# A four-layer graph kernel: the step to the next block of nodes taken out of phases of its own and into the passes

### Which function is being tuned?

```python
edge_index = jnp.stack([src, dst])
h = jnp.maximum(_layernorm(x, axis=-1), 0.0)
x = x + _L0_gnn_ref(h, edge_attr_32, src, dst, L0_gnn_W, L0_gnn_b)   # sum of [h[src], edge], then a product
h = jnp.maximum(_layernorm(x, axis=-1), 0.0)
x = x + _L1_gnn_ref(h, edge_attr_32, edge_index, ...)                # softmax over a node's edges
h = jnp.maximum(_layernorm(x, axis=-1), 0.0)
x = x + _L2_gnn_ref(h, edge_index, edge_weight, edge_weight_n2)      # weighted sum of h[src]
h = jnp.maximum(_layernorm(x, axis=-1), 0.0)
x = x + _L3_gnn_ref(h, edge_index, edge_type_8, ...)                 # attention with relations
return x
```

### What does the change do?

The phases named `_next` are gone. In the passes of layers 0, 1 and 3 the same four updates are done by GpSimd behind the end of its gathers, in the pass of layer 2 by VectorE, between the last stages of its pipeline and behind it. Each update waits only for the last reader of its tensor in the pass. `base` is loaded into registers eight batches at a time, hence `LAST_BASES_LOAD`.

```diff
+LAST_BASES_LOAD = N_BATCHES - UNROLL + 1
...
+        def next_places(eng, c):
+
+            c.do(eng.tensor_scalar(dst_rel[:, :], dst_rel[:, :], float(-WINDOW), None, ALU.add))
+            for t in range(2):
+                c.do(eng.tensor_copy(dst_pairs[:, :, t], dst_rel[:, :]))
+
+        def next_lane(eng, c):
+
+            c.do(eng.tensor_scalar(window_lane[:, :], window_lane[:, :], float(WINDOW), None, ALU.add))
+
+        def next_bases(eng, c):
+
+            c.do(eng.tensor_scalar(base[:, :], base[:, :], WINDOW, LAST_BASE, ALU.add, ALU.min))
+
         def windows_loop(name, sweep):
...
                 sweep()
-                with Phase(nc, name + "_next") as ph:
-                    s = ph.sem("set")
-                    block = ph.open()
-
-                    @block.vector
-                    def _(dve):
-                        c = Chain(dve, s)
-                        c.do(dve.tensor_single_scalar(dst_rel[:, :], dst_rel[:, :],
-                                                      float(-WINDOW), ALU.add))
-                        for t in range(2):
-                            c.do(dve.tensor_copy(dst_pairs[:, :, t], dst_rel[:, :]))
-
-                        c.do(dve.tensor_single_scalar(window_lane[:, :], window_lane[:, :],
-                                                      float(WINDOW), ALU.add))
-                        c.do(dve.tensor_scalar(base[:, :], base[:, :], WINDOW, LAST_BASE,
-                                               ALU.add, ALU.min))
...
@@ layer 0, GpSimd
                         end_gathers(pool)
+                        c = Chain(pool, s_next)
+                        pool.wait_ge(s_onehot, N_BATCHES)
+                        next_places(pool, c)
+                        next_lane(pool, c)
+                        pool.wait_ge(s_added, LAST_BASES_LOAD)
+                        next_bases(pool, c)
...
@@ layer 2, VectorE
-                        pipeline(dve, [(2, pick), (7, add), (2, fold), (3, plain)])
+                        c = Chain(dve, s_next)
+
+                        def places(b):
+                            if b.i is None and b.off == N_BATCHES - 1:
+                                done(dve, s_onehot, b)
+                                next_places(dve, c)
+                                next_lane(dve, c)
+                        pipeline(dve, [(2, pick), (7, add), (2, fold), (3, plain), (4, places)])
+                        next_bases(dve, c)
...
@@ layer 1, GpSimd
                         end_gathers(pool)
+                        c = Chain(pool, s_next)
+                        next_places(pool, c)
+                        pool.wait_ge(s_hot, N_BATCHES)
+                        next_lane(pool, c)
+                        pool.wait_ge(s_looked, LAST_BASES_LOAD)
+                        pool.wait_ge(s_den, LAST_BASES_LOAD)
+                        next_bases(pool, c)
...
```

More of the change, by code:

```diff
@@ L932, in sweep @@
                     s_edge = [ph.sem(f"edge{n}") for n in range(RING)]
-                    s_own, s_saved = ph.sem("own"), ph.sem("saved")
+                    s_own, s_saved, s_next = ph.sem("own"), ph.sem("saved"), ph.sem("next")
                     block = ph.open()
@@ L1079, in sweep @@
                     s_hot = [ph.sem(f"hot{n}") for n in range(2)]
+                    s_next = ph.sem("next")
                     block = ph.open()
@@ L1265, in sweep @@
                     s_spill = [ph.sem(f"spill{n}") for n in range(ROW_RING)]
-                    s_table, s_took, s_chain = (ph.sem(n) for n in ("table", "took", "chain"))
+                    s_table, s_took, s_chain, s_next = (
+                        ph.sem(n) for n in ("table", "took", "chain", "next"))
                     block = ph.open()
```

### What did one profiled run look like?

One profiled execution on the slowest core, in us unless ns is written; L12 is line 12 of the kernel. 1 busy time (PEld: TensorE's weight loads), 2 busy tenths in 40 slices (PEclk: granted clock), 3 DMA queues, 4 the chain that ended last, 5 costly groups with the idle time before them and its releaser, 6 DMA issues. The chain is left out here.

```text
span 7052.4 us, 137099 instructions
## 1 busy us (share of the span) xinstructions
PE 4337.8 (62%) x28783; PEld 2976.8 (42%) x28784; DVE 4231.9 (60%) x20788; ACT 3144.7 (45%) x10007; POOL 5164.6 (73%) x5918
## 2 busy tenths in 40 slices
PE   4333333333346656666656659898777777777774
PEld 3333333333343323333223337776455555555553
DVE  4333333333337666666666678888776666666666
ACT  1000000000014555555555548887466666666664
POOL 6777777777747777777777758886577777777774
PEclk6555555555567777766676679999777777777776
DMA  4333333333336666666666647775533333333331
GB/s 136 96 104 104 101 99 104 104 103 96 104 80 161 170 169 169 170 169 171 169 169 170 170 138 243 236 241 197 174 81 80 78 80 78 80 80 78 80 80 48
DMA packets 658227, 909.24 MB, mean 129 GB/s; under 512 B 141934, under 2 KB 424624, under 8 KB 657905
## 3 DMA queue, kind: packets, MB, share of 16 engines
q1 hardware_dynamic: 481126, 599.15, 27.2%
q0 software_dynamic: 175648, 308.58, 19.1%
q10 hardware_dynamic: 1357, 0.47, 0.0%
HBM read 697.55 MB, written 210.23 MB: 129 GB/s over the span
## 5 line engine op out<-in xcount | busy, mean ns | idle before, releaser
L792 POOL DMA_INDIRECT rows<-src_rows,idx_slots x1568 | 1500.8, 957 | 533.8 <-issue 477.1
L792 POOL DMA_INDIRECT rows<-node_rows,idx_slots x1568 | 1500.5, 957 | 505.1 <-issue 474.5
L792 POOL DMA_INDIRECT rows<-rel_rows,idx_slots x1568 | 1486.7, 948 | 510.6 <-issue 449.0
L1226 PE MATMUL bank<-onehot,ones 128*128 128x512 f32 x1568 | 1245.0, 889 | 10.4 <-ACT onehot L1235 10.4
L1235 ACT ACTIVATE onehot<-ident,fresh_slots 128x128 f32<-128x128 f32 x3136 | 989.3, 386 | 38.3 <-DVE fresh_slots L1362 33.6
L994 ACT ACTIVATE rows<-edge_in 128x128 f32<-128x128 f32 x392 | 120.4, 309 | 1806.8 <-PE bank L1014 1800.3
L1043 DVE TENSOR_TENSOR wide_room<-bank,wide_room 96x128 f32 x392 | 112.4, 287 | 1322.2 <-PE bank L1014 1321.9
L1323 PE MATMUL bank<-w_e,edge_in 128*128 128x256 f32 x784 | 402.7, 610 | 749.2 <-DVE onehots L871 719.5
L1014 PE MATMUL bank<-onehots,rows 128*96 128x128 f32 x1568 | 393.9, 433 | 590.8 <-issue 534.4
L1014 PE MATMUL bank<-onehot,rows 128*96 128x128 f32 x1568 | 386.5, 428 | 599.4 <-issue 319.4
L1306 ACT ACTIVATE onehot<-onehots,exp_bias 128x512 bf16<-128x512 f32 x392 | 283.0, 722 | 947.7 <-DVE max_by_chunk L1404 886.6
(11 more groups left out here) (278 smaller groups left out, 10084.6 us busy)
## 6 DMA issues: line engine op xcount, KB each, us to landing
edge_in<-dst_line SPq DMA_DIRECT2D x392, 256.0 KB
spill<-rows SPq DMA_DIRECT2D x392, 256.0 KB
rows<-spill SPq DMA_DIRECT2D x392, 256.0 KB, 3.1
hot_rows<-rows SPq DMA_DIRECT2D x98, 712.0 KB, 3.7
onehots<-hot_rows SPq DMA_DIRECT2D x98, 712.0 KB, 4.5
onehots<-src_low SPq DMA_DIRECT2D x98, 512.0 KB, 6.4
edge_in<-in_ea_l SPq DMA_DIRECT2D x98, 256.0 KB, 4.0
rows<-node_rows,idx_slots POOLq DMA_INDIRECT x1568
```

The costliest lines, as they stand in the source:

```text
L792: pool.indirect_dma_start(out=to[:, b.slot(ROW_RING), g, :], out_offset=None, in_=table, in_offset=bass.IndirectOffsetOnAxis(ap=idx_slots[ ...
L1226: return pe.matmul(bank, ones[:, :], diag[:, b.slot(2), :, :].rearrange("p g e -> p (g e)"), start=start, stop=True)
```

### What were the times without the change?

| | |
|---|---|
| median of 3 executions | 7049.03 us (7047.74 to 7056.94) |
| profiled execution: its own time | 7054.17 us |
| profiled execution: span | 7052.4 us |
| GpSimd (POOL) busy | 5164.6 us, 73% |
| TensorE matmul (PE) busy | 4337.8 us, 62% |
| VectorE (DVE) busy | 4231.9 us, 60% |
| ScalarE (ACT) busy | 3144.7 us, 45% |
| gathers, each layer of 0, 1, 3 | 1568 instructions of 0.95 us, about 1500 us busy and 510 us idle in between |
| phase "next", DVE's first instruction | at 2053.28, 4116.50, 4897.81 and 6988.70 us |

### Did it help?

The kernel needs nearly the same time, 0.18% more.

The changed kernel takes 7063.45 us, median of 40 executions (7051.6 to 7078.16), against 7050.57 us before (40 executions, 7041.12 to 7060.07). The ratio is 1.0018 with a 95% interval of 1.0013 to 1.0023: slower by about 12.7 us. The profiled execution has a span of 7067.3 us against 7052.4, 14.9 us more.

The account below looks back on a forecast made before the run. Passes were taken as set by the gathers' issue, with nothing overlapping at the barriers between them. Gains by layer, 0.1 + 4.5 + 3.4 + 4.5 = 12.5 us (0.18%), gave 7036.5 us, range 7027 to 7047.

Parts of the forecast that it names:

- the outcome held most likely: Whole kernel: a time within 0.2% of the one before, given a chance of 0.59.
- Each removed phase is worth about 4.5 us if the moved work hides: End of each pass: of 6.5 us without overlap in layer 0, some 2.0 us of barriers and loop end should remain.
- GpSimd needs about 6.5 us: GpSimd's updates: about 1.5 us for the first, 3.9 to 4.4 for two casts, 0.7 for the small ones, waits included.
- a gain of 0.1 us: Layer 0's end, nearly without drain: GpSimd ends 4 us behind the last add, next phase starts near 2057.9 instead of 2058.03.
- It ends before the drain: 4.5 us gained: Layers 1 and 3: idle GpSimd finishes its updates before the drain ends (some 14 us in layer 3), gaining 4.5 us each.
- way to slower: GpSimd's casts take 5 us, not 2, stretching VectorE's drains; shifted code slows the gathers' loop some 0.3%: 7065 us, chance 0.04.
- The passes themselves should stay as they are: Passes of all layers: their time is set by the gathers' issue, so the change should leave it unaltered.
- 3.4 us stay: Layer 2's end: VectorE's updates exceed its 2.5 us slack, the pass ends about 1.2 us later, leaving 3.4 of 4.6.

### Why was the prediction wrong?

Forecast was 12.5 us faster; measured was 12.7 us slower. The main cause is the engine to which the updates went. The removal of the four phases is worth 19 us (7032.66 us with the updates left out, against 7054.26 before, ratio 0.9973). The updates as placed take back some 21 us at the ends of the passes, and in the builds that have them on GpSimd in layer 0 layer 1's gathers cost another 11 us. With the same updates on VectorE behind its own last work, and still no phase, the kernel took 7046.84 us against 7054.26 before, ratio 0.9992 (0.9983 to 1.0001). That the loss came to lie within 0.2%, the outcome held most likely, is luck: the forecast had it as a gain.

**"Each removed phase is worth about 4.5 us if the moved work hides": right.** With the updates left out, each of the four ends, from a pass's last work to the next phase, is 4.6 to 5.0 us shorter.

**"GpSimd needs about 6.5 us": mis-sized.** It needs 10.07 us. The first update was costed as the copy of the same size, 1.49 us; it is an add of an immediate and takes 4.19 us, and took 4.19 with VectorE idle. The two small updates together take 1.75 us, of which that of the 392 bases is 1.53; 0.7 had been allowed. Only the two casts, 3.9 us, were as forecast. In layer 0, where GpSimd is last, this turns a gain of 0.1 us into a loss of 3.7. The Trainium skill, "GPSIMD Engine Reference", section "Engine selection", calls GpSimd roughly line-rate for elementwise work of one input. Here the update with an add isn't near that (4.19 us to VectorE's 0.98), so the measurement decides; the copy of the same size, 1.49 us, comes nearer, but VectorE has none of that size here to set beside it.

**"It ends before the drain: 4.5 us gained" in layers 1 and 3: wrong.** GpSimd does end before the drain, but the drain gets longer by its work. Beside it, VectorE's short instructions stalled, most of them with two inputs from SBUF: in layer 1 a maximum of 128x1 took 3.13 us in place of 0.15 and two products of 128x64 took 1.9 us in place of 0.2, in layer 3 three of the kind took 2.65, 1.71 and 1.72 us in place of 0.16. Layer 1's drain grew from 10.1 to 16.5 us, layer 3's from 14.8 to 18.7. When GpSimd was made to wait until VectorE had finished, the drains were back at 10.1 and 14.8 us. So layer 1 lost 1.8 us against before, and layer 3 gained 0.7, where 4.5 each had been forecast. The Trainium skill, "GPSIMD Engine Reference", section "Specifications", lists GpSimd's SBUF interfaces as shared with VectorE, with contention for VectorE's instructions in a two-port mode or with two SBUF inputs; the trace agrees, as six of the seven stalled ones read two tensors from SBUF (the seventh, with a single one, took 0.82 us, where 0.41 was the longest before). The prediction had this stall only in its way to slower, which gave 7065 us and a chance of 0.04. Measured was near that time, but by other amounts: the casts of the updates took 1.9 to 2.0 us and not the 5 that it had, the add was what was slow, and the slower gathers came in one layer of three, by 0.6% of that pass.

**"The passes themselves should stay as they are": wrong by 11 us.** Layer 1's 1568 gathers took 953 ns each in the median and not 946, which is 11 us from the first to the last (1988.1 against 1977.2). With GpSimd's updates in layer 0 alone they stayed at 953, with those in layers 1 and 3 alone they were at 946. It isn't the work of the updates that lingers, at least not always: with five one-column updates in layer 0 the slow level (952) was in layers 0 and 3, in layer 0 before any update had run, and layer 1 was at 946. A second profiled execution of that kernel had the same three levels, and 1 or 16 padding instructions on GpSimd ahead of layer 1's gathers in the changed kernel changed none. So the level seems to belong to the build, as far as one repeat can tell. The cause stays open.

**Layer 2, "3.4 us stay": right in the main, 3.0 measured.** There VectorE does the updates itself, partly in the slack of its drain. They cost 2.0 us and not 1.2, and the removal gave 5.0 us and not 4.6; the two errors partly cancel.

The sum as measured: +3.7 + 1.8 - 3.0 - 0.7 at the ends, +11 in layer 1's gathers, 12.8 us, against 12.7 by the ratio. That they agree so closely is partly luck, as the two profiled executions differ by 14.9 us. Of the 25 us between forecast and measurement some 14 are at the ends, nearly all of it GpSimd's cost and the stalls beside it, and 11 are the gathers.

### What carries over to other kernels?

An engine that is idle isn't free: before small elementwise work is moved to GpSimd, cost that very operation there (an add of an immediate was 2.8 times a copy of the same size), and look at whether VectorE has short dependent instructions of two SBUF inputs to do meanwhile, as here such an instruction could stall for most of a GpSimd instruction (3.13 us beside one of 4.19). The removal of a phase and the placing of its work are two changes: here the first gained 19 us and the second lost 32. And in a kernel bound by thousands of gathers, look at their minimum and median in every build, since 7 ns on each of 1568 is 11 us and hides any gain of a few microseconds.

### What did the runs show that was not expected?

- The issue of a gather has two levels, 944 to 946 ns and 952 to 953 ns, by layer and by build, in the minimum as well as the median. A layer at the slow level costs some 11 us, of 1977 in layer 1.
- GpSimd took 4.19 us for an add of an immediate to 128x1568 f32, with and without VectorE at work, and 1.49 us for a copy of it. A cast of it to bf16 took 1.9 to 2.0 us in the updates. In the reset behind layer 1, before the change too, two such casts took 5.01 and 5.06 us, beside VectorE's products of 128x3200 with two inputs from SBUF, so the wait can fall on GpSimd as well.
- A VectorE instruction on 128x1 took 3.13 us while GpSimd ran a 4.19 us instruction; in these two drains no VectorE instruction with an input from PSUM was seen to stall beside it by more than 0.1 us.
